# An order of steps for each engine, T products in quarters and in a bank of their own, and a scan state added back by an identity product

## The chip, the cores and the metric

The kernel runs on one core of a Trainium2 chip. The metric is the device time of one execution in microseconds (us), as the median of several runs. The core has five engines that take their instructions in written order and wait for each other by semaphores: TensorE (PE, matrix products), VectorE (DVE), ScalarE (ACT), GpSimd (POOL) and SyncE (SP, which here only starts transfers).

## The reference

Eight sequences of 256 tokens with 128 features go through one layer: layer norm, a delta-rule attention with four heads of 32, and a mixture of eight experts of which two are chosen for each token. Cut to what matters:

```python
q, k, v = (silu(short_conv(x @ W.T)) for each of the three)
beta = sigmoid(x @ Wb.T)
q, k = l2norm(q), l2norm(k);  v = v * beta;  kb = k * beta
A = where(tri, 0, -(kb @ k.T))                  # per chunk of 32 tokens
T = (I - A)^-1                                  # lower triangular, by rows
u, w = T @ v, T @ kb
for each of the 8 chunks:                       # the scan
    u_i = u - w @ S
    o   = q @ S + tril(q @ k.T) @ u_i           # "delta"
    S   = S + k.T @ u_i
short, longp = fir(v, 3 taps), fir(v, 63 taps)
p = softmax(gelu([x, stats of (short, longp, delta, v)] @ w1 + b1) @ w2 ...)   # the gating
x = x + rmsnorm(sum(p_i * path_i)) @ Wo.T
s = softmax(layernorm(x) @ Wg);  two best experts of eight
x = x + sum(score * (silu(h @ W11) * (h @ W12)) @ W2)
```

## The kernel before, in words

Tokens are worked on in four pairs of sequences (p = 0 to 3, 512 tokens each). For every pair there are these parts, each cut into named steps:

- Convolution and projection of q and k on PE (`conv`, four parts, L609), beta (`beta`, L621), SiLU on ScalarE (L937, L941), transposes and norms on VectorE and a power on GpSimd (`rn`, L456).
- Scores `g` in two halves (L557, from the tile `taps_room`, in which normalised keys and queries lie after the start) and their masks on VectorE. The masked blocks go out to DRAM (`blocks_out`, L352) and come back turned; GpSimd inverts 16x16 blocks (`inv`, L468 to L477; pair 0 does it on VectorE), and the result goes through DRAM again (`blocks_in`, L363, L368).
- The T products on PE, each 64 products of 32x32 through the helper at L557: `t16` (reads `a_off_t`), `t32` (reads `y_sb`), and `w` (reads `kb`). Between them ScalarE and VectorE copy or add. All three write PSUM bank 7.
- The scan: steps u(n) and s(n) for n = 0 to 7. PE's u step gives u_i in bank 4, ScalarE copies it (L1086), PE's s step adds to the state, which stays in bank 3 over the whole scan, and makes the outputs in bank 2; ScalarE copies the state (L1095). Behind the last, `delta` copies the outputs (L1031).
- The gating: means and variances of the four paths, hidden products (`hx`, L784, on x; `hs`, L790, on the statistics), logits (L798), softmax, mix, output product (`out`, L807), layer norm (its square on ScalarE at L1072, its root on GpSimd at L531), router (L849) and ranks, and position products (L771 to L777). The last of these, `out`, `x2t`, `router` and `pos`, use bank 7 too, as do the expert steps `x` and `ft`.
- For pairs 0 to 2 the experts are routed: GpSimd scatters rows to DRAM by slot, SP fetches them in four chunks (`xg`), and eight units of two tiles follow: `x` (transpose of rows, L722), `gv` (gate and value, L735), `si` and `fu` (SiLU and product), `ft` (transposes of the fused rows, L746), `fe`, `dn` (L761). Pair 3 runs all experts densely (L668, L697).

One list, PLAN, holds all steps. Every engine walks through this same list and does those steps that it has a part in. A scan of a pair is 32 slots long; its 16 steps stand at every second slot, and a table, BESIDE, says which step of which other pair stands in which slot: gating and slots of the pair before, experts of the pair before that, and scores, inverse, T and convolution of the pairs behind. So during scan 3 the experts of pair 1 run, and behind it the gating of pair 3 together with the experts of pair 2, and last the dense experts of pair 3. Steps of one slot stand in the same order on all engines.

PE's waits for a bank go through this helper, which waits for the reader of the step that had the bank last:

```python
def bank_of(bank, name, value):
    if held_by[bank] is not None:
        pe.wait_ge(s[held_by[bank][0]], held_by[bank][1])
    held_by[bank] = (name, value)
    return ps[bank]
```

## Time and profile before

| what | us |
|---|---|
| median of 3 runs (451.19 to 455.9) | 453.41 |
| the profiled execution | 454.55 |
| its span, from the first to the last instruction | 452.8 |
| PE busy | 329.3 |
| VectorE busy | 252.4 |
| ScalarE busy | 154.6 |
| GpSimd busy | 140.7 |

The span is what the trace can be cut into; the rest of the profiled execution lies around it. Busy times of different engines overlap. In a timeline row the first number is the start, the second the time to the end of the last instruction that the row holds, and the brackets say how long the engine stood before it and what ended that. An f32 product counts as two or more records, so that 64 products of 32x32 show as 128 in a row. "issue" is a wait for which the profile shows no releaser.

### The profile page before, as it was taken

To read this page: it belongs to the slowest core of one execution; us is meant where nothing else is said; L and a number is where in the kernel's file an instruction comes from. 1 tells how busy PE (TensorE), PEld (TensorE's weight loads), DVE (VectorE), ACT (ScalarE), POOL (GpSimd) and SP (SyncE) were. 2 spreads that over 40 slices of the span, in tenths; PEclk is the share of its full clock that TensorE was granted. 3 is DMA by queue.
4 is the path that set the end of the run, shared out by engine and by line. 5 is a ranking of instruction groups with operands and counts; after the bars stand their busy time and mean duration, and the time that the engine had idled before them with its cause. 6 is when DMAs were issued, how large, how long until landed. Compare 5 with 4: busy or idle time off the path is not lost.

```text
span 452.8 us, 14317 instructions
## 1 busy us (share of the span) xinstructions
PE 329.3 (73%) x6211; PEld 243.3 (54%) x6211; DVE 252.4 (56%) x573; ACT 154.6 (34%) x279; POOL 140.7 (31%) x234
## 2 busy tenths in 40 slices
PE   7997947289457866637878885677875475768997
PEld 7445823176343434634567674446664244656886
DVE  3897611554644835854585394328667227735564
ACT  2445311111414124114553441355352174352231
POOL 4754000518700183181026326400205700203300
PEclk9999978579856968556998865699995599898999
DMA  8364140032200200221030032300101410101000
GB/s 268 120 241 62 14 117 3 1 41 95 37 4 1 40 2 1 42 73 43 25 62 25 3 71 75 99 25 25 50 25 54 120 33 23 48 23 36 29 25 23
DMA packets 57548, 23.81 MB, mean 53 GB/s; under 512 B 36624, under 2 KB 54800, under 8 KB 57360
## 3 DMA queue, kind: packets, MB, share of 16 engines
q1 hardware_dynamic: 54368, 18.45, 16.3%
q0 software_dynamic: 1536, 3.15, 2.3%
q10 hardware_dynamic: 1584, 1.31, 0.9%
q8 instruction: 50, 0.82, 0.7%
q14 instruction: 10, 0.08, 0.1%
HBM read 13.40 MB, written 9.50 MB: 51 GB/s over the span
## 4 chain that ended last, share of the span: by engine, by line
PE 47%; DVE 19%; issue 12%; DMA 7%; ACT 7%; POOL 6%; SPq 1%; DVEq 0%; POOLq 0%; ACTq 0%
PE psum L557 9%; PE psum L735 5%; PE psum L668 4%; PE psum L761 4%; PE psum L609 3%; PE psum L784 3%; PE psum L589 3%; PE psum L697 3%; PE psum L746 2%; PE psum L798 2%; DVE toep_room L1501 2%; PE psum L790 2%; DMA t<-t_d 2%; DMA a_d<-a_hc 2%; POOL xg_d L497 2%
## 5 line engine op out<-in xcount | busy, mean ns | idle before, releaser
L497 POOL DMA_INDIRECT xg_d<-cen,slots x24 | 23.5, 979 | 42.5 <-DVE slots L1359 34.5
L456 POOL TENSOR_TENSOR rn<-ss,mh 128x16 f32<-128x16 f32 x8 | 23.1, 2907 | 42.3 <-DVE ss L1198 42.3
L746 PE MATMUL psum<-ident,v_room 128*128 128x128 f32 x90 | 15.3, 291 | 25.8 <-DVE v_room L1395 8.2
L761 PE MATMUL psum<-w_sb,v_room 128*128 x180 | 30.5, 321 | 0.6 <-ACT v_room L1005 0.6
L1395 DVE TENSOR_TENSOR v_room<-toep_room,psum 128x512 f32<-128x512 f32 (+1 forms) x24 | 15.6, 651 | 27.0 <-ACT toep_room L998 26.6
L507 POOL DMA_INDIRECT back<-yg_d,slots x24 | 22.9, 954 | 24.3 <-DMA yg_d<-yg 15.4
L761 PEld LDWEIGHTS psum<-w_sb,v_room 128*128 128x128 f32 x180 | 27.7, 229 | 3.2 <-issue 1.6
L487 POOL TENSOR_TENSOR g<-gm,mh 128x16 f32<-128x16 f32 x4 | 11.8, 2939 | 50.5 <-DVE gm L1514 50.3
L461 POOL TENSOR_TENSOR a_off_t<-a_t,off_up 128x512 f32<-128x512 f32 x4 | 6.0, 1494 | 66.8 <-DVE a_t L1239 66.8
L746 PEld LDWEIGHTS psum<-ident,v_room 128*128 128x128 f32 x90 | 9.7, 144 | 31.5 <-issue 9.3
L1005 ACT ACTIVATE v_room<-psum 128x512 f32<-128x512 f32 (+1 forms) x24 | 13.7, 570 | 33.9 <-PE psum L746 33.9
L557 PE MATMUL psum<-v_hc,toep_room 32*32 32x64 f32 x768 | 23.3, 282 | 1.5 <-DVE v_hc L1173 1.5
L609 PE MATMUL psum<-xnp,wqc 128*128 128x512 f32 x32 | 20.0, 762 | 5.4 <-ACT kf L937 5.4
L557 PEld LDWEIGHTS psum<-v_hc,toep_room 32*32 32x32 f32 x768 | 20.5, 121 | 5.4 <-issue 3.0
L998 ACT ACTIVATE toep_room<-psum 128x512 f32<-128x512 f32 (+1 forms) x24 | 13.7, 570 | 22.9 <-PE psum L735 22.8
L1040 ACT ACTIVATE psq<-toep_room 128x512 f32<-128x512 f32 x16 | 10.1, 629 | 28.9 <-DVE toep_room L1461 26.6
L1095 ACT ACTIVATE s_sb<-psum 128x64 f32<-128x64 f32 x28 | 6.2, 222 | 40.0 <-PE psum L557 39.8
L557 PEld LDWEIGHTS psum<-vb,t_t 32*32 32x32 f32 x512 | 10.5, 120 | 15.7 <-issue 15.2
L986 ACT ACTIVATE toep_room<-psum 128x512 f32<-128x512 f32 x16 | 9.6, 598 | 27.6 <-PE psum L668 24.9
L557 PE MATMUL psum<-vb,t_t 32*32 32x32 f32 x512 | 13.8, 212 | 6.5 <-ACT s_sb L1095 5.8
L1421 DVE TENSOR_TENSOR v_room<-toep_room,psum 128x512 f32<-128x512 f32 x16 | 10.9, 686 | 13.1 <-PE psum L668 11.8
L557 PE MATMUL psum<-taps_room 32*32 32x64 f32 x512 | 10.5, 239 | 9.6 <-issue 8.1
(260 smaller groups left out, 900.2 us busy)
## 6 DMA issues: line engine op xcount, KB each, us to landing
xg<-xg_d SPq DMA_DIRECT2D x12, 256.0 KB, 3.4
xg_d<-t SPq DMA_DIRECT2D x2, 1024.0 KB, 8.5
toep_room<-in_toep SPq DMA_DIRECT2D x1, 1536.0 KB, 11.9
yg_d<-wvc SPq DMA_DIRECT2D x6, 256.0 KB, 2.3
a_d<-a_hc SPq DMA_DIRECT2D x4, 256.0 KB, 3.8
t<-t_d SPq DMA_DIRECT2D x4, 256.0 KB, 3.4
v_room<-in_w SPq DMA_DIRECT2D x1, 1024.0 KB, 7.2
v_room<-in_w ACTq DMA_DIRECT2D x1, 1024.0 KB, 5.5
```

Source lines behind the costliest of these rows:

```text
L456: pool.tensor_tensor(rn[:, a, :], ss[:, a, :], mh[:, 0:M], ALU.pow).then_inc(s["rn_ready"], 1)
L497: pool.indirect_dma_start(xg_d[b % 2][:, :], to, cen2[:, j, :], None).then_inc(s["scattered"], 16)
L507: pool.indirect_dma_start(back[:, k, j, :], None, yg_d[c % 2][:, :], of).then_inc(s["gathered"], 16)
L557: ins = pe.matmul(bank[q, col:col + n], lhs(q), rhs(q), skip_group_check=True, **kw)
L609: ins = pe.matmul(ps[bank][:, :], w[:, k, :], xnp[:, bass.ds(u * 2, 2), k:k + L], start=(k == 0), stop=(k == 3))
L668: ins = pe.matmul(bank[:, :], a[cols].bitcast(F32R), c[:, :].bitcast(F32R), start=(k == 0), stop=(k == 2))
L735: ins = pe.matmul(bank[:, :], a.bitcast(F32R), w[:, at].bitcast(F32R), start=(k == 0), stop=(k == 2))
L746: ins = pe.transpose(bank[:, at:at + P], gfu[:, i % 2, tile % 2, P * f:P * f + P], ident[:, :])
L761: ins = pe.matmul(ps[Y_BANK[k]][:, P * (tile % CHUNK):P * (tile % CHUNK) + P], gfu_t[:, i % 2, at:at + P], w2_cols[:, of], start=(f == 0), ...
L998: act.activation(sg[:, i % 2, :].rearrange("p (a f) -> p a f", a=2)[:, 0:n, :], psum[:, 5:5 + n, 0:FF], ACT.Silu).then_inc(s["gsil"], 1)
L1005: act.activation(gfu_t[:, i % 2, 0:n], ps[YB][:, 0:n], ACT.Copy).then_inc(s["fe_ready"], 1)
L1395: dve.tensor_tensor(gfu[:, i % 2, 0:n, :], sg[:, i % 2, :].rearrange("p (a f) -> p a f", a=2)[:, 0:n, :], psum[:, 5:5 + n, FF:2 * FF], ALU ...
```

## The change

PLAN, BESIDE and the functions that build them are gone. In their place stands ORDER, a table written out with one list of steps for each engine; the lists hold the same steps, but two engines need no longer agree on the order. Beside it:

- `t16`, `t32` and `w` become four steps each, of 16 of the 64 products; only the first quarter waits. They, and `out`, `x2t`, `router` and `pos`, use bank 3 (TB). Bank 7 keeps logits, `x` and `ft`.
- The state of the scan no longer stays in a bank. u and s share bank 4. For n > 0 an s step starts with a product of the identity with the copied state, which puts the old state back, and adds to that.
- u(0) waits for T (`t32_ready`) and not for w; u(1) waits for w.
- beta has two buffers, and keys times beta (`kb`) is a step of its own. q and k share one SiLU buffer (`qkf`), so the SiLU of q waits for the transpose of k.
- The two steps that loaded ScalarE's tables by hand ahead of GELU and exp are gone; they load where they are needed.

```diff
-SLOTS = 4 * NC
-BESIDE = [
...
-PLAN = BEFORE + [item for p in range(NPAIR) for item in scan_of(p)] + BEHIND + [("store", LAST, 0)]
+ORDER = {
...
+    "POOL": """
+        rn:1:0 off:1:0 inv:1:0 inv:1:1 inv:1:2 rn:2:0 mix_root:0:0 off:2:0 ln_root:0:0 inv:2:0 inv:2:1 inv:2:2 rn:3:0
...
+def steps_of(engine):
+    for step in ORDER[engine].split():
+        what, p, i = step.split(":")
+        yield what, int(p), int(i)
...
-        beta = sb("beta", M, C)
+        beta_two = [sb(f"beta_{k}", M, C) for k in range(2)]
...
+        SCAN, OUTPUTS = ps[4], ps[2]
+        u_ps, s_ps = (SCAN[:, 2 * DH * k:2 * DH * k + 2 * DH] for k in range(2))
...
-            for what, p, i in PLAN:
-                if what in steps:
-                    steps[what](p, i)
+            for what, p, i in steps_of("PE"):
+                steps[what](p, i)
...
-            def t32(p, _):
+            def t32(p, part):
                 held()
-                bank = bank_of(YB, "t32_ready", p + 1)
-                pe.wait_ge(s["y_ready"], p + 1)
-                pe.wait_ge(s["t16t_ready"], p + 1)
-                chunks(range(M), lambda m: bank, 32, lambda q, m: y_sb[q, m, :],
+                if part == 0:
+                    bank_of(TB, "t32_ready", p + 1)
+                    pe.wait_ge(s["y_ready"], p + 1)
+                    pe.wait_ge(s["t16t_ready"], p + 1)
+                chunks(quarter(part), lambda m: ps[TB], 32, lambda q, m: y_sb[q, m, :],
                        lambda q, m: t16_t[q, m, :]).then_inc(s["t32_done"], 1)
...
             def scan_u(p, n):
                 if n == 0:
-                    pe.wait_ge(s["w_ready"], p + 1)
+                    pe.wait_ge(s["t32_ready"], p + 1)
                     pe.wait_ge(s["vb_ready"], p + 1)
                 else:
                     pe.wait_ge(s_ready[n - 1], p + 1)
+                if n == 1:
+                    pe.wait_ge(s["w_ready"], p + 1)
...
             def scan_s(p, n):
                 if n < NC - 1:
+                    if n:
+                        pe.matmul(s_ps, ident[:, :], s_sb[:, :, :].rearrange("p k d -> p (k d)"), start=True, stop=False,
+                                  skip_group_check=True)
                     for k in range(2):
                         m = k * NC + n
-                        ins = heads(ps[3], DH * k, DH, lambda q: kn[q, m, :], lambda q: u_sb[q, k, :],
-                                    start=(n == 0 and k == 0), stop=(n == NC - 2))
+                        ins = heads(s_ps, DH * k, DH, lambda q: kn[q, m, :], lambda q: u_sb[q, k, :],
+                                    start=(n == 0), stop=True)
```

The order on PE in the first scan, before: `vb,t_t` with `s_sb,wneg_t` are a u step, `u_sb,kn` begins an s step, and `taps_room 32x64` are scores of the next pair.

```order
L557 MATMUL psum<-u_sb,kn 32x32 x8
L557 MATMUL psum<-u_sb,attn 32x32 x8
L557 MATMUL psum<-vb,t_t 32x32 x4
L557 MATMUL psum<-s_sb,wneg_t 32x32 x4
L557 MATMUL psum<-vb,t_t 32x32 x4
L557 MATMUL psum<-s_sb,wneg_t 32x32 x4
L557 MATMUL psum<-taps_room 32x64 x64
L557 MATMUL psum<-u_sb,kn 32x32 x8
```

And in the changed kernel, PE from its s(0,4) on; the line numbers are four lower there, and L884 is the identity product.

```order
L884 MATMUL psum<-s_sb,ident 128x64
L553 MATMUL psum<-u_sb,kn 32x32 x8
L553 MATMUL psum<-s_sb,taps_room 32x32 x4
L553 MATMUL psum<-u_sb,attn 32x32 x4
L553 MATMUL psum<-s_sb,taps_room 32x32 x4
L553 MATMUL psum<-u_sb,attn 32x32 x4
L553 MATMUL psum<-taps_room 32x64 x32
L553 MATMUL psum<-vb,t_t 32x32 x4
```

Both halves of the scores stood behind u(0,1); the first now stands behind s(0,4), and the second behind u(0,6).

PE at the end of scan 3, before: the outputs of the last step, then the rows of pair 2 (`xg`), the hidden product of pair 3 and the first unit of pair 2.

```order
L557 MATMUL psum<-s_sb,taps_room 32x32 x4
L557 MATMUL psum<-u_sb,attn 32x32 x4
L722 MATMUL psum<-ident,xg 128x128 x4
L708 TENSOR_LOAD words x2
L784 MATMUL psum<-xnp,late_sb 128x512 x2
L735 REGISTER_ALU
L735 ISA
L735 MATMUL psum<-w_hi,x_hi 128x512
```

The same place on PE in the changed kernel, where the units are still those of pair 1.

```order
L553 MATMUL psum<-s_sb,taps_room 32x32 x4
L553 MATMUL psum<-u_sb,attn 32x32 x4
L767 MATMUL psum<-picked,tri 128x32
L769 MATMUL psum<-picked,ones 128x24
L769 MATMUL psum<-picked,ones 128x16
L769 MATMUL psum<-picked,ones 128x8
L773 MATMUL psum<-picked,ones 128x8 x4
L742 MATMUL psum<-ident,v_room 128x128 x4
L780 MATMUL psum<-xnp,late_sb 128x512
L731 REGISTER_ALU
L731 ISA
L731 MATMUL psum<-w_hi,x_hi 128x512
```

The position products of pair 2 moved behind the scan, and between them and the rows of pair 2 there now stand four and a half units of pair 1.

ScalarE in the middle of scan 1, before: `u_sb` and `s_sb` are the copies of u(n) and of the state (here from u(1,3) on), `psq<-cen` is the square of pair 0's layer norm, `qf`, `tb` and `qk_sq` belong to pair 3, and `x2t` to the router of pair 0.

```order
L1086 ACTIVATE u_sb<-psum 128x64
L1095 ACTIVATE s_sb<-psum 128x64
L941 ACTIVATE qf<-psum 128x512
L1086 ACTIVATE u_sb<-psum 128x64
L1072 ACTIVATE psq<-cen 128x512
L1095 ACTIVATE s_sb<-psum 128x64
L954 ACTIVATE tb<-psum 128x512
L945 ACTIVATE qk_sq<-qk_hc 128x1024
L1076 ACTIVATE x2t<-psum 128x512
```

ScalarE in the changed kernel from u(1,2) on; `qkf` is the SiLU of the keys of pair 3, and `psq<-toep_room` are squares of the paths of pair 1.

```order
L1095 ACTIVATE u_sb<-psum 128x64
L1081 ACTIVATE psq<-cen 128x512
L945 ACTIVATE qkf<-psum 128x512
L1049 ACTIVATE psq<-toep_room 128x512 x2
L1104 ACTIVATE s_sb<-psum 128x64
L1095 ACTIVATE u_sb<-psum 128x64
L1085 ACTIVATE x2t<-psum 128x512
L1104 ACTIVATE s_sb<-psum 128x64
```

The square moved from behind u(1,4) to behind u(1,2), ahead of the copy of the state s(1,2). On GpSimd the whole inverse of pair 2 now stands behind the root of the same layer norm, of which a part stood ahead of that root before.

## Rows read from the trace of the kernel before

**Rows 1.** The page, part 1: busy us, share of the span, instructions

```profile
PE 329.3 (73%) x6211; PEld 243.3 (54%) x6211; DVE 252.4 (56%) x573; ACT 154.6 (34%) x279; POOL 140.7 (31%) x234
```

**Rows 2.** Windows: stretch, length, busy PE PEld DVE ACT POOL, PEclk, DMA share, GB/s

```profile
82.40:124.30 41.90, 26.91 (x917) 19.58 (x915) 22.82 (x33) 8.54 (x21) 25.28 (x35) 0.79 0.23 47
124.30:139.00 14.70, 7.49 (x433) 6.64 (x433) 5.38 (x10) 2.08 (x5) 0.00 (x0) 0.50 0.01 3
139.00:197.40 58.40, 39.46 (x871) 24.81 (x869) 38.33 (x92) 17.39 (x37) 20.84 (x39) 0.70 0.13 21
197.40:207.60 10.20, 6.03 (x296) 5.24 (x296) 2.43 (x4) 1.19 (x2) 7.87 (x5) 0.50 0.26 76
207.60:287.50 79.90, 60.46 (x1308) 46.96 (x1310) 45.60 (x105) 32.90 (x62) 28.75 (x47) 0.80 0.21 48
287.50:349.40 61.90, 46.92 (x788) 35.25 (x787) 39.79 (x100) 29.73 (x58) 11.06 (x11) 0.89 0.13 38
349.40:408.60 59.20, 37.90 (x184) 27.99 (x185) 27.43 (x58) 25.81 (x40) 14.24 (x13) 0.85 0.17 50
408.60:452.80 44.20, 39.43 (x224) 34.27 (x223) 25.29 (x69) 10.06 (x17) 7.66 (x8) 0.94 0.10 29
```

**Rows 3.** Timeline of PE in scan 0: start, us, line, tiles, count, idle before

```profile
89.63 1.93 PE L557 MATMUL psum<-taps_room 32*32 32x64 f32 x64 [7.19 <-issue]
```

**Rows 4.** Timeline of SP's queue: pair 1's blocks out and back

```profile
95.09 0.36 SPq L352 DMA_DIRECT2D a_d<-a_hc  x1
...
119.70 0.37 SPq L368 DMA_DIRECT2D t<-t_d  x1
```

**Rows 5.** Timeline of POOL: three steps of the inverse of pair 1

```profile
107.49 2.26 POOL L475 TENSOR_TENSOR prod<-a_it,t_it 128x50 f32<-128x50 f32 x1
109.82 0.28 POOL L477 TENSOR_TENSOR t_it<-t_it,prod 128x50 f32<-128x50 f32 x1
...
116.14 0.22 POOL L477 TENSOR_TENSOR t_it<-t_it,prod 128x14 f32<-128x14 f32 x1
```

**Rows 6.** Timeline of PE: a filter block, a scan step, the first T product

```profile
103.42 0.84 PE L557 MATMUL psum<-v_hc,toep_room 32*32 32x64 f32 x24
...
120.05 0.23 PE L557 MATMUL psum<-vb,t_t 32*32 32x32 f32 x5 [2.83 <-ACT s_sb L1095]
...
122.80 0.33 PE L557 MATMUL psum<-vb,t_t 32*32 32x32 f32 x8 [0.48 <-ACT s_sb L1095]
...
124.30 1.92 PE L557 MATMUL psum<-t,a_off_t 32*32 32x32 f32 x127 [0.85 <-DMA t<-t_d]
127.73 0.21 PE L557 MATMUL psum<-t,a_off_t 32*32 32x32 f32 x1 [1.50 <-issue]
```

**Rows 7.** Timeline of ACT: pair 0's delta, and its layer norm's square

```profile
133.07 0.60 ACT L1031 ACTIVATE delta_hc<-psum 128x512 f32<-128x512 f32 x1 [4.51 <-PE psum L557]
...
172.88 0.63 ACT L1072 ACTIVATE psq<-cen 128x512 f32<-128x512 f32 x1
```

**Rows 8.** Timeline of PE later: T of pair 2, positions and rows of pair 2

```profile
197.39 1.61 PE L557 MATMUL psum<-t_t,y_sb 32*32 32x32 f32 x93 [4.99 <-DVE t_t L1531]
...
337.16 0.38 PE L771 MATMUL psum<-picked,tri 128*128 128x32 f32 x2 [1.78 <-DVE picked L1337]
...
356.79 1.08 PE L722 MATMUL psum<-ident,xg 128*128 128x128 f32 x4 [7.41 <-DMA xg<-xg_d]
```

**Rows 9.** Timeline of DVE: the second split of weights

```profile
107.31 2.29 DVE L1590 TENSOR_TENSOR w_lo<-v_room,w_hi 128x2048 fp32r<-128x2048 f32 x1
```

**Rows 10.** Groups by form, PE: hidden products and logits; busy, mean ns, idle before

```profile
L784 PE MATMUL psum<-xnp,late_sb 128*128 128x512 f32 x16 | 14.8, 1084 | 0.0
...
L790 PE MATMUL psum<-stats_t,late_sb 128*128 128x512 f32 x16 | 8.1, 628 | 0.0
...
L798 PE MATMUL psum<-hm,w2e 128*128 128x512 f32 x16 | 7.9, 618 | 3.2 <-DVE gx_lo L1387 3.2
```

**Rows 11.** The page, part 5: transposes of the fused rows

```profile
L746 PE MATMUL psum<-ident,v_room 128*128 128x128 f32 x90 | 15.3, 291 | 25.8 <-DVE v_room L1395 8.2
```

254 lines of the change are left out of this document (133 added, 121 removed).

## The prediction

> **What bounds the kernel now.** I read the page first. TensorE (PE) is the busiest engine, 329.3 of 452.8 us, 73% of the span, and no other engine passes 56% [rows 1]. [...] I cut the span at the places where the work changes: up to 124.3 the first scan with the wait for the second pair's inverse; to 139.0 the T products of pair 1; to 197.4 scan 1; to 207.6 the rest of T for pair 2; to 287.5 scan 2; to 349.4 scan 3; to 408.6 the experts of pair 2 beside the gating of pair 3; then the dense feed-forward of pair 3. PE is busy for 39.4 of 44.2 us in the last stretch and for only 264.6 of the 370.4 us in all eight: 105.8 us idle, 101 of them ahead of the dense part. So it is order, and not PE's work, that sets the time: PE takes its instructions in one written order and stands while the next one waits.
>
> The timeline shows where. In scan 0 PE stands 7.19 us at the scores of pair 1 [rows 3], though the next scan step, queued behind them, needs nothing of them. The path that then decides runs from the masked scores through DRAM, the inverse on GpSimd and DRAM again: the blocks leave at 95.09 [rows 4], GpSimd's last step starts at 116.14 [rows 5], and the first T product starts at 124.30 [rows 6]. Only behind two T products does PE reach the last output of scan 0, so its copy (delta) is at 133.07 and the gating of pair 0 begins there; the square of its second layer norm is at 172.88 [rows 7]. Later PE stands 4.99 us for a transpose that VectorE holds behind gating work, and 7.41 us for rows that the scatter has just brought [rows 8].
>
> **The change part by part.** All times below are of the profiled execution: span 452.8, 454.55 in all, so 1.75 around the span; the median of the runs is 453.41, 1.1 lower.
>
> (a) Scan 0 is no longer held. Its step takes 2.75 us, from 120.05 to 122.80 [rows 6]. In the new order a 0.84 us block of the long filter [rows 6] stands in each of a step's two gaps, and I take 3.1 for a step. The first half of the scores now stands behind s(0,4) and the second behind u(0,6): from 82.4, where u(0,1) ends in both, 3.5 steps give 93.3 for the first half instead of 89.63, and the second, with 1.9 for the first and 1.5 more steps, starts near 100. With 1.9 for that half and 0.8 for its masks the blocks leave near 102.5, some 7 us later than 95.09. Against that, GpSimd's step at 107.49 took 2.26 us where the next took 0.28, while VectorE's 2.29 us split of weights ran [rows 5, 9]; in the new order that split is in front of the masks, so 2 us come back. T of pair 1 starts at 129.3, 5 later; bounds 0 and 8. But scan 0 has ended near 106, so the gating of pair 0 starts some 26 us earlier, and its hidden products and logits, 7.7 us of PE per pair (14.8, 8.1 and 7.9 over four pairs) [rows 10], fall into the wait for T.
>
> (b) T to scan 1. The 14.7 us stretch holds three products, one after another [rows 2]. The third (w) now follows u(1,0): minus a third, 4.9; a half of scores comes in, plus 1.9 [rows 3]. 129.3 + 14.7 - 4.9 + 1.9 = 141.0.
>
> (c) Scan 1. 39.5 us busy in 58.4 [rows 2]. Out go one T product (1.9) and the 7.7 of pair 0; in come w and half the scores (3.0) and six identity products. Rows show no such product; the nearest has the same 128x128 weights and 32 columns: 0.38 us for its two records [rows 8]. With 64 columns it is between nothing (hidden in the wait for ScalarE's copy) and 0.76 (the lower clock); I take 0.38, 2.3 per scan. Busy 35.2. Idle was 18.9, largely waits on the gating, now 26 us ahead; I take 6 and keep 18.9 as the other end. 141.0 + 41.2 = 182.2.
>
> (d) T of pair 2, in bank 3, which nothing else of the scan holds: hidden products 3.7, two products 9.8, w 4.9, 1 for the statistics product that stands in the addition's wait: scan 2 starts at 201.6, before 207.6. Splitting in quarters saves nothing where the quarters follow one another, as in pairs 0 to 2.
>
> (e) Scan 2, with experts of pair 0. Busy 60.5 of 79.9 [rows 2]; out 5.7 (pair 1's hidden products), in 7.7 (pair 2's) and 2.3: 64.8. Idle was 19.4. The largest named wait on this path is the transposes of the fused rows, 25.8 us in the run, behind VectorE [rows 11]: they stood straight behind the product whose result they turn, and now a scan step or other expert's work lies between. I take 10 idle: 276.4.
>
> (f) Scan 3. Four and a half of the eight units of pair 1's experts move behind it. One unit costs PE (37.9 - 7.7 - 2.5)/8 = 3.5 us by the stretch before the dense part, 2.5 being my estimate for the small gating products [rows 2, 10]. 46.9 - 7.7 - 15.8 + 2.3 = 25.7, and 6 idle of 15: scan 3 ends at 308.1 instead of 349.4.
>
> (g) To the dense part. The moved units fill what was the 7.41 us wait. From the position products (337.16) to the first rows of pair 2 (356.79) took 19.6 us [rows 8]: rows at 328.2. Then eight units: 3.5 each if PE never waits, 6.5 as before ((408.6 - 356.79)/8); I take 5.0, since a unit's products wait for SiLU and product of the last: 368.2.
>
> (h) Dense part 44.2, its order nearly full before: span 412.4, time 414.2.
>
> The second buffer for beta and the key product as a step of its own cost no instruction; they let beta of the next pair be written before v times beta of this one is done. Bank 3 and the scan's one bank cost the identity products and nothing else.
>
> One rule speaks for a cost that I left out. In the row, a T product runs 127 matmuls and then PE has 1.50 us of "issue" before the last [rows 6]: its 256 instructions (128 weight loads, 128 matmuls) take 3.4 us, 75 per us. The Trainium skill, "Runtime: NRT & Kernel Launch", section "Instruction fetch mechanics", says that instructions arrive in blocks of 256 and that fetching is hidden because issue is slower. By that rule the gap is something else and a denser order pays nothing. If the gap is the supply of instructions, scan 0 with its filter blocks (some 260 per step) needs 3.5 us for a step instead of 3.1, 3 us over seven steps, inside the range.
>
> **The rivals.**
> 1. *The order helps half as much.* The waits change owner: each engine's own order ties it to times of the others, and every late one stops all behind it. For it: VectorE has 45.6 us of work in 79.9 and GpSimd 28.8 in scan 2 [rows 2], so no engine is free enough to absorb lateness. Against: most waits name work that now stands much earlier. Half of the idle I removed comes back (13 + 9 + 9, half is 16) and the unit goes from 5.0 to 5.75 (6): 436.
> 2. *PE becomes full.* Idle 3, 5 and 3 in the scans, unit 4.25: 414 - 11 - 6 = 397. For it: 94% of the highest clock and 89% busy in the dense part [rows 2]; a PE that never stands might also keep the higher clock in T, where 0.50 (1.2 of 2.4 GHz) is granted now. Against: the chain of the gating is one long series of small steps.
> 3. *Slower: scan 1 hangs on the gating.* ScalarE's new order puts the square of pair 0's layer norm and the SiLU of pair 3 ahead of the copy of the state s(1,2). In before that square is at 172.88 [rows 7], when the scan is at its fifth step. If the gating gains little, the scan stands at its third copy until then; 5.5 more steps at 5.1 us (41.2 over eight) bring its end to 201, scan 2 to 220.4, and stretches of the old length (79.9 + 61.9 + 59.2 + 44.2) end at 465.6, 467 with the rest. It decides from the point where the square comes after about 158 us; I expect it near 149. GpSimd's inverse of pair 2, now behind the same layer norm's root, pulls the same way.
> 4. *No change*: idle as before in every scan (+31) and units at 6.5 (+12), 457; a little less of both lands within 1% of before. For it: a plan of order removes no dependency. Against: the two longest waits named above are of PE's own order.
>
> **How the numbers follow.** Forecast (405 to 428) 0.50; rival 1 (428 to 449) 0.24; rival 2 (below 405) 0.06; within 1% of before, which is what a measurement can tell from no change, 0.08; slower 0.12. Faster by over 1%: 0.80. The range goes from rival 2 to just over the edge of no change, 396 to 451. Most of what it leaves out is on the slow side.
>
> **What would show it.** Right: the first half of pair 1's scores starts after 92 with no long wait and the delta of pair 0 is copied before 110; T of pair 1 starts between 124 and 132; the square of pair 0's layer norm before 158; scan 3 ends before 320; the expert rows of pair 2 find PE at work; the dense part takes 43 to 46. Wrong: PE idle in the seven stretches ahead of the dense part still near 100, ScalarE's state copies waiting on VectorE in scan 1, or a dense part that starts after 395.

## The result, and the profile of the changed kernel

The changed kernel takes 384.05 us (median of 4 runs, 381.43 to 384.74) where the kernel before took 454.65 beside it (4 runs, 451.19 to 456.96): ratio 0.8442, 95% interval 0.8371 to 0.8513, so 15.6% less. The forecast was 414 with a range of 396 to 451. The direction was right; the time lies 12 us below the range, and the gain is 71 us where 40 were forecast. Some executions of a kernel come out over 1.5% above its fastest; the ratios here leave them out, the medians do not.

The profiled execution has a span of 381.6 us. The page, part 1, answers to [rows 1]:

```profile
PE 316.4 (83%) x6259; PEld 239.4 (63%) x6259; DVE 249.7 (65%) x573; ACT 151.2 (40%) x269; POOL 140.6 (37%) x234
```

PE does the same products as before and the identity products too, yet it is busy for 13 us less, and idle for 65.2 us instead of 123.5. Busy time by stretch, to be read against [rows 2] line by line (stretch, length, busy PE PEld DVE ACT POOL, PEclk, DMA share, GB/s). The cuts are at the same places of the work but for the first, which is 82.40 us in both: there u(0,1) had just ended before, and in the changed kernel it had ended 4.2 us earlier. In order: scan 0 with the wait for the inverse; T of pair 1; scan 1; T of pair 2; scan 2 with T of pair 3; scan 3; up to the dense part; the dense part.

```profile
82.40:129.67 47.27, 36.19 (x816) 23.36 (x817) 25.90 (x49) 14.28 (x27) 13.95 (x33) 0.68 0.13 19
129.67:139.31 9.64, 6.06 (x357) 5.85 (x361) 9.29 (x16) 1.75 (x3) 8.03 (x3) 0.50 0.02 4
139.31:171.94 32.63, 26.56 (x830) 19.46 (x821) 23.05 (x62) 11.41 (x27) 17.65 (x34) 0.87 0.19 28
171.94:184.89 12.95, 10.43 (x409) 6.42 (x410) 7.90 (x14) 4.97 (x7) 8.83 (x9) 0.88 0.15 44
184.89:251.45 66.56, 57.72 (x1319) 44.52 (x1317) 50.51 (x122) 32.99 (x62) 24.77 (x41) 0.90 0.22 49
251.45:284.66 33.21, 27.25 (x687) 23.36 (x685) 21.06 (x51) 15.54 (x37) 12.23 (x10) 0.85 0.26 74
284.66:340.46 55.80, 46.50 (x279) 37.44 (x271) 33.56 (x81) 29.46 (x47) 19.52 (x18) 0.97 0.25 70
340.46:381.60 41.14, 37.69 (x230) 32.95 (x229) 25.41 (x70) 11.73 (x20) 7.64 (x8) 1.00 0.11 31
```

Scan 0 got longer: from ScalarE's copy of u(0,1) to the start of T it takes 51.4 us (78.30 to 129.67) where it took 41.8. So did T of pair 2, from 10.2 to 13.0 us, but it now holds its first product too, which stood in scan 1, and the hidden products of pair 1. All others got shorter: T of pair 1 from 14.7 to 9.6, scan 1 from 58.4 to 32.6, scan 2 from 79.9 to 66.6, scan 3 from 61.9 to 33.2, the experts behind it from 59.2 to 55.8 with four and a half units more, the dense part from 44.2 to 41.1. The copy of u(0,1), in the kernel before and in the changed one:

```profile
82.50 0.22 ACT L1086 ACTIVATE u_sb<-psum 128x64 f32<-128x64 f32 x1 [0.85 <-PE psum L557]
```

```profile
78.30 0.22 ACT L1095 ACTIVATE u_sb<-psum 128x64 f32<-128x64 f32 x1 [0.79 <-PE psum L553]
```

In the column PEclk (the granted clock as a share of 2.4 GHz) scan 0 fell from 0.79 to 0.68, scan 1 rose from 0.70 to 0.87, T of pair 2 from 0.50 to 0.88, scan 2 from 0.80 to 0.90.

Three places of PE's timeline. The first half of the scores follows the outputs of a scan step with no wait, where [rows 3] had 7.19 us. T of pair 1 still waits for DRAM, and behind its second product stands a gap of 1.50 us like that of [rows 6]. In T of pair 2 wide products stand in front and between, and the first T product runs its 128 records in 1.55 us with no gap.

```profile
95.43 1.94 PE L553 MATMUL psum<-taps_room 32*32 32x64 f32 x64
...
129.67 1.93 PE L553 MATMUL psum<-t,a_off_t 32*32 32x32 f32 x128 [4.63 <-DMA t<-t_d]
133.69 1.93 PE L553 MATMUL psum<-t_t,y_sb 32*32 32x32 f32 x128 [2.08 <-DVE t_t L1544]
137.11 1.93 PE L553 MATMUL psum<-taps_room 32*32 32x64 f32 x64 [1.50 <-issue]
...
172.30 3.28 PE L780 MATMUL psum<-xnp,late_sb 128*128 128x512 f32 x4 [0.41 <-issue]
175.51 1.55 PE L553 MATMUL psum<-t,a_off_t 32*32 32x32 f32 x128
177.98 0.45 PE L553 MATMUL psum<-t_t,y_sb 32*32 32x32 f32 x31 [0.92 <-ACT y_sb L1072]
179.31 1.28 PE L553 MATMUL psum<-t_t,y_sb 32*32 32x32 f32 x97 [0.88 <-issue]
180.51 1.99 PE L786 MATMUL psum<-stats_t,late_sb 128*128 128x512 f32 x4
...
306.56 1.06 PE L718 MATMUL psum<-ident,xg 128*128 128x128 f32 x4
340.46 0.48 PE L664 MATMUL psum<-x_hi,w_hi 128*128 128x512 f32 x1
```

The row at 306.56, the first rows of pair 2, stands without the 7.41 us wait of [rows 8]; eight units lie between it and the dense part at 340.46, 4.24 us each. ScalarE's copy of pair 0's outputs and the square of its layer norm, which answer to [rows 7]:

```profile
110.50 0.60 ACT L1040 ACTIVATE delta_hc<-psum 128x512 f32<-128x512 f32 x1 [3.96 <-PE psum L553]
150.25 0.62 ACT L1081 ACTIVATE psq<-cen 128x512 f32<-128x512 f32 x1
```

And three groups (busy, mean ns, idle before): the transposes of the fused rows, which answer to [rows 11], the identity product, and the hidden products, which answer to [rows 10]:

```profile
L742 PE MATMUL psum<-ident,v_room 128*128 128x128 f32 x90 | 14.5, 281 | 2.4 <-ACT v_room L1014 2.0 <-DVE v_room L1408 0.4
L884 PE MATMUL psum<-s_sb,ident 128*128 128x64 f32 x48 | 12.2, 348 | 1.4 <-ACT u_sb L1095 1.4
L780 PE MATMUL psum<-xnp,late_sb 128*128 128x512 f32 x16 | 9.4, 704 | 1.1 <-ACT yg L1026 0.7 <-issue 0.4
```

The transposes wait 2.4 us instead of 25.8. A hidden product's record takes 704 ns where it took 1084: the same instruction on the same data.

### The profile page after: what moved, and what is told of

Its sections match the earlier page's. It is cut to its first block, busy times and chain, and to the rows that moved or that the text cites. A ratio compares the mean times of both kernels' runs of the same rounds, so it can differ in the third digit from the quotient of the medians.

```text
span 381.6 us, 14408 instructions
## 1 busy us (share of the span) xinstructions
PE 316.4 (83%) x6259; PEld 239.4 (63%) x6259; DVE 249.7 (65%) x573; ACT 151.2 (40%) x269; POOL 140.6 (37%) x234
## 4 chain that ended last, share of the span: by engine, by line
PE 57%; DVE 12%; issue 10%; DMA 7%; POOL 6%; ACT 5%; SPq 0%; DVEq 0%; POOLq 0%; ACTq 0%
PE psum L553 16%; PE psum L605 7%; PE psum L664 6%; PE psum L731 5%; PE psum L585 4%; PE psum L693 3%; PE psum L757 2%; PE psum L786 2%; PE psum L884 2%; POOL xg_d L494 2%; PE psum L794 2%; POOL back L504 2%; PE psum L718 1%; PE psum L780 1%; PE psum L742 1%
## 5 line engine op out<-in xcount | busy, mean ns | idle before, releaser
L494 POOL DMA_INDIRECT xg_d<-cen,slots x24 | 25.3, 1054 | 40.9 <-DVE slots L1372 32.6
L1408 DVE TENSOR_TENSOR v_room<-toep_room,psum 128x512 f32<-128x512 f32 (+1 forms) x24 | 15.6, 650 | 21.2 <-ACT toep_room L1007 19.6
L757 PE MATMUL psum<-w_sb,v_room 128*128 x180 | 26.1, 290 | 2.5 <-ACT v_room L1014 2.5
L757 PEld LDWEIGHTS psum<-w_sb,v_room 128*128 128x128 f32 x180 | 23.8, 200 | 4.7 <-issue 3.6
L1007 ACT ACTIVATE toep_room<-psum 128x512 f32<-128x512 f32 (+1 forms) x24 | 13.7, 570 | 20.1 <-PE psum L731 19.9
L553 PE MATMUL psum<-vb,t_t 32*32 32x32 f32 x512 | 15.0, 214 | 4.9 <-ACT s_sb L1104 3.1
L553 PEld LDWEIGHTS psum<-vb,t_t 32*32 32x32 f32 x512 | 11.6, 122 | 10.9 <-issue 10.3
L605 PE MATMUL psum<-xnp,wkc 128*128 128x512 f32 x32 | 17.1, 671 | 1.0 <-DVE wbe L1171 1.0
L553 PE MATMUL psum<-s_sb,taps_room 32*32 32x32 f32 x448 | 13.8, 217 | 4.7 <-issue 3.3
L1095 ACT ACTIVATE u_sb<-psum 128x64 f32<-128x64 f32 x32 | 7.1, 221 | 25.5 <-PE psum L553 25.4
L553 PE MATMUL psum<-u_sb,attn 32*32 32x32 f32 x512 | 15.5, 213 | 2.0 <-issue 2.0
L605 PE MATMUL psum<-xnp,wqc 128*128 128x512 f32 x32 | 16.9, 665 | 0.0
```

What stands on the lines that cost most here:

```text
L494: pool.indirect_dma_start(xg_d[b % 2][:, :], to, cen2[:, j, :], None).then_inc(s["scattered"], 16)
L553: ins = pe.matmul(bank[q, col:col + n], lhs(q), rhs(q), skip_group_check=True, **kw)
L605: ins = pe.matmul(ps[bank][:, :], w[:, k, :], xnp[:, bass.ds(u * 2, 2), k:k + L], start=(k == 0), stop=(k == 3))
L757: ins = pe.matmul(ps[Y_BANK[k]][:, P * (tile % CHUNK):P * (tile % CHUNK) + P], gfu_t[:, i % 2, at:at + P], w2_cols[:, of], start=(f == 0), ...
L1007: act.activation(sg[:, i % 2, :].rearrange("p (a f) -> p a f", a=2)[:, 0:n, :], psum[:, 5:5 + n, 0:FF], ACT.Silu).then_inc(s["gsil"], 1)
L1408: dve.tensor_tensor(gfu[:, i % 2, 0:n, :], sg[:, i % 2, :].rearrange("p (a f) -> p a f", a=2)[:, 0:n, :], psum[:, 5:5 + n, FF:2 * FF], ALU ...
```

## The experiments

All times are medians of the runs beside the kernel before on the same chip (447 to 459 us there); a ratio is to that, with its 95% interval. e1 to e4 ran side by side on one chip, and so did e5 to e8, e9 to e12, e13 to e15, and e16 with e17; from one of these groups to another only ratios can be compared.

### The order or the other parts?

**e1**: the changed kernel with the common list in place of the table.

```diff
-ORDER = {
...
+ORDER = {engine: the steps of PLAN that the engine has, in PLAN's order; quarters in a row, "kb" behind "norm"}
```

> All parts of the change (bank 3 for T, quarters, identity product, two buffers for beta, u(0) ahead of w) with one difference: every engine walks through the common list of the kernel before, quarters one behind another, the key product behind its norm. Theory A (the order makes the gain, the other parts only allow it): 440 to 460 us, PE idle for about 115 us of the span and a granted clock near 0.82, as before. Rival B (the parts pay by themselves, above all u(0) ahead of w and T in a bank that no other step holds): 400 to 430 us, with the T stretches of pairs 1 and 2 some 5 us shorter each.

Measured: 453.69 us, ratio 1.0061 (1.0016 to 1.0106), PE busy 325.4 of a span of 445.3 in its profile, so 120 us idle. Theory A: a bank of their own for T, quarters, an identity product, two buffers for beta and u(0) ahead of w save nothing by themselves; the time is that of the kernel before within about one per cent.

**e11** takes away one of them under the new order: the bank. For that the four quarters of a T product stand together, which by itself changes nothing that can be told (e12, below).

```diff
-        GATE, VALUE, YB, QB, TB, HIDDEN, LAST_HALF = (5, 0), (6, 1), 7, 1, 3, (0, 1), 2
+        GATE, VALUE, YB, QB, TB, HIDDEN, LAST_HALF = (5, 0), (6, 1), 7, 1, 7, (0, 1), 2
...
-            return (4, 2, TB, YB)[e % 4]
+            return (4, 2, 3, YB)[e % 4]
...
 DVE
-router:1:0 stats:2:0 x:0:3
+x:0:3 router:1:0 stats:2:0
```

> The changed kernel with T products, out, x2t, router and positions back in bank 7, which logits, the rows and the fused rows use; for that the four quarters stand together, and VectorE's low rows of pair 0's last chunk one step earlier. Theory A (the order makes the gain, a bank of their own is what lets it run): each change of owner now waits for the last reader, some 0.8 us at x2t, router, positions and out of two pairs and at T of pairs 2 and 3, 5 to 12 us more than the run beside it. Rival (what stands in between hides the hand-over): within 2 us of it.

Measured: 400.79 us where the changed kernel (e9, below) took 386.41 beside it; ratio 0.8873 (0.8828 to 0.8919) against 0.8535 (0.8482 to 0.8588). So 14 us, more than expected. In the profiles the copies of u(2,7) and u(3,0) lie 46.5 us apart instead of 36.8. Between scans 2 and 3 the steps of both kinds now take turns in bank 7, and PE stands at one change of owner after another: rows wait for the reader of x2t, positions for that of the logits (lb), fused rows for those of the positions (spot), of T's first product (y_sb) and of its second (t_t):

```profile
224.98 0.66 PE L719 MATMUL psum<-ident,xg 128*128 128x128 f32 x4 [0.69 <-ACT x2t L1086]
239.64 0.41 PE L768 MATMUL psum<-picked,tri 128*128 128x32 f32 x2 [1.58 <-DVE lb L1495]
243.16 1.12 PE L743 MATMUL psum<-ident,v_room 128*128 128x128 f32 x4 [1.31 <-DVE spot L1365]
254.33 0.66 PE L743 MATMUL psum<-ident,v_room 128*128 128x128 f32 x4 [1.18 <-ACT y_sb L1073]
260.02 0.44 PE L743 MATMUL psum<-ident,v_room 128*128 128x128 f32 x2 [0.69 <-DVE t_t L1558]
```

In the common order all parts together are worth nothing; in the new one the bank alone is worth 14 us. It is part of what lets the order run. The second buffer for beta and u(0) ahead of w were not taken away under the new order, so what they are worth there is not known.

**e9** (the changed kernel again), **e12** (quarters together) and **e10** (no identity product, so that the old state is missing from the sum and the outputs are wrong) ran beside it.

```diff
 PE (e12)
-w:1:0 s:1:0 w:1:1 w:1:2 w:1:3
+w:1:0 w:1:1 w:1:2 w:1:3 s:1:0
...
-t16:3:0 dn:0:4 dn:0:5 t16:3:1 t16:3:2 t16:3:3 ft:0:6 t32:3:0 gv:0:7 t32:3:1
+t16:3:0 t16:3:1 t16:3:2 t16:3:3 dn:0:4 dn:0:5 ft:0:6 t32:3:0 t32:3:1 t32:3:2 t32:3:3 gv:0:7
```

```diff
 scan_s (e10)
-                    if n:
-                        pe.matmul(s_ps, ident[:, :], s_sb[:, :, :].rearrange("p k d -> p (k d)"), start=True, stop=False,
-                                  skip_group_check=True)
```

> The changed kernel itself, beside the three that follow, so that differences of 1% can be told. All theories: 382 to 386 us.

> The changed kernel with the four quarters of every T product one behind another: only w of pair 1 and the first two products of pair 3 change. The forecast said that quarters save nothing in pairs 0 to 2, but the first state step of pair 1 stands between the quarters of w there: 0 to 1 us. In pair 3 two products of the experts fill in while instructions arrive: up to 2 us. Expected 0 to 3 us more than the run beside it.

> The changed kernel without the identity product: the old state is left out of the sum, so that each step's state is only what it adds. 24 products less. By the forecast's 0.38 us each, all on the path: 9 us less, 375. By the spacing in the trace of the changed kernel (the next record starts 0.25 us later at the high clock, 0.6 at the low one), with PE 82 to 87% busy in the scans: 5 to 8 us less than the run beside it. Rival (hidden in the wait for ScalarE's copy of u): 0 to 2 us less.

Measured: e9 386.41 us (381.5 to 386.69), e12 385.07 (383.4 to 386.7), e10 384.53 (381.77 to 390.85). The quarters give nothing that can be told. Without the identity product the median is 2 us lower and the span of the one profile 3.5 (384.7 and 381.2), although PE's busy time falls from 321.3 to 309.1; the intervals of the ratios (0.8459 to 0.8575 for e10, 0.8482 to 0.8588 for e9) overlap, so that its cost is a few us at most and may be nothing. In these two profiles the scans 1, 2 and 3, from ScalarE's copy of u(0) to that of u(7), get shorter by 2.1, 3.8 and 3.3 us (from 33.5, 29.5 and 32.6): there the product is on the path, much as forecast (2.3). But from u(7) of scan 2 to u(0) of scan 3 e10 takes 41.5 instead of 36.8 us and gives scan 2's part back. PE is idle there for 8.5 us instead of 4.6: 1.7 us more stand behind the layer norm's root, which GpSimd takes, and some 2.5 more are gaps in T of pair 3 for which the profile shows no releaser. Whether every execution of e10 does that, one profile does not show.

### Does each stretch pay for itself?

**e2, e3, e4, e15** change from one order to the other at the first step of scan 2 or of scan 3: what each engine can do before that step in the first order, then the steps that are left in the second.

```diff
+done = what each engine has done in the first order when PE stands at "u:2:0" (e2, e3) or "u:3:0" (e4, e15)
+ORDER[engine] = done[engine] + [step for step in second[engine] if step not in done[engine]]
```

> The changed kernel up to the first step of scan 2, behind that the steps that are left in the common order of the kernel before. Theory A1 (each stretch pays for itself): scan 2 starts near 185 as in the changed kernel, and from there to the end it takes 245 us as in the kernel before (452.8 less 207.6): span 430, time 432. Rival C (a stretch only pays because the next one takes up what comes early; otherwise it is given back): above 442. Rival D (what comes early from scans 0 and 1 lets the common order wait less): below 420.

> The common order of the kernel before up to the first step of scan 2, behind that the order of the changed kernel. Theory A1: scan 2 starts near 207, and from there it takes 197 us as in the changed kernel (381.6 less 184.9): span 404, time 407. Rival C: the new order behind waits for the gating of pairs 0 and 1, which comes later here: above 420, with PE idle in scan 2 above 16 us instead of 8.8.

> The changed kernel up to the first step of scan 3, behind that the common order. Theory A1: scan 3 starts near 251 and from there to the end it takes 165 us as in the kernel before: span 417, time 419; so 35 of the 70 us stand behind the start of scan 3. Rival C: above 430. Rival D: below 408.

> The common order of the kernel before up to the first step of scan 3, behind that the order of the changed kernel. If the gains of the stretches add: scan 3 starts near 287, from there to the end it takes 130 us as in the changed kernel (381.6 less 251.5): span 417, time 420, and with e4 (419.8) the two halves give 31 and 34 of the 66 us between the two kernels. If they hang together: above 430.

| | order up to the cut, behind it | expected if each pays | measured | ratio |
|---|---|---|---|---|
| e2 | new to scan 2, common | 432 | 438.29 (430.74 to 440.43) | none |
| e3 | common to scan 2, new | 407 | 406.99 | 0.9017 (0.8959 to 0.9075) |
| e4 | new to scan 3, common | 419 | 419.77 | 0.9341 (0.9297 to 0.9385) |
| e15 | common to scan 3, new | 420 | 436.75 | 0.9676 (0.9618 to 0.9735) |

e3 and e4 came out at the sum within 1 us. The four runs of e2 reach from 430.74, which is the sum, to 440.43, too far apart to say whether it comes out there. In e15 most of the gain behind its cut is gone, and the timelines of ScalarE and PE say where it went: in the new order ScalarE squares the mix of pair 2 (psq<-oh) ahead of the copy of u(3,0). Here the gating of pair 2 has not begun when scan 3 is due, so PE does its hidden products and logits first (283.98 to 293.14), the square waits 6.53 us for VectorE, and PE's s(3,0) stands 9.03 us behind it.

```profile
301.65 0.63 ACT L1070 ACTIVATE psq<-oh 128x512 f32<-128x512 f32 x1 [6.53 <-DVE oh L1522]
302.19 0.20 ACT L1097 ACTIVATE u_sb<-psum 128x64 f32<-128x64 f32 x1
```

```profile
302.49 0.44 PE L555 MATMUL psum<-u_sb,kn 32*32 32x32 f32 x16 [9.03 <-issue]
```

e4 gives 31 us and e15 gives 14, each to the kernel before beside it; the whole change gave 65 beside e9 and 71 in the first comparison. So 20 us or more come only with both. Rival C holds for scan 3: its order pays because the gating of pair 2 already stands inside scan 2.

### What made PE's products shorter?

Theory K: PE's products take about half their time where PE was kept at wide work; rival S: the supply of instructions or a partner sets their time, and the granted clock only goes along. **e5** puts wide products that nobody reads into three of the waits of the kernel before; **e6** into the wait ahead of T in the changed kernel; **e7** into its scan 0.

```diff
+            def keep_at_work(n, bank):
+                pe.wait_ge(s["long_ready"], 4)
+                for _ in range(n):
+                    pe.matmul(ps[bank][:, :], ident[:, :], xnp[:, 0:2, KS:KS + L], start=True, stop=True)
...
+e5, PLAN of before: 4 ahead of ("conv", 3, 2), 3 ahead of ("pos", 0, 0), 5 ahead of ("t32", 2, 0), bank 6
+e6, PE: 8 ahead of t16:1:0, bank 6
+e7, PE: 1 behind each of s:0:0 to s:0:6, bank 7, waiting for v_silu instead of long_ready
```

> The kernel before with twelve wide products (128x512, the identity with the input, into bank 6, which nobody reads) in three of PE's longest waits of scan 1 and T of pair 2: four ahead of the third part of the convolution of pair 3 (waited 5.4 us), three ahead of the position products of pair 0 (3.3 us), five ahead of the second T product of pair 2 (5.0 us). Theory K (the size was missed because PE's work itself takes half the time where PE was kept at wide work, and the forecast took its durations from before): the wide part of the convolution behind the first wait takes 2.0 us instead of 3.8, the second and third T product of pair 2 take near 2.5 us each instead of 3.4 to 4.9, the hidden product behind them 2.0 instead of 3.8; scan 2 starts 4 to 8 us earlier, the time is 443 to 448. Rival S (these durations are set by the supply of instructions or by the partners, and the granted clock only goes along): the same durations as before within 0.3 us, time 449 to 456.

> The changed kernel with eight such wide products in the wait of 4.6 us ahead of the first T product of pair 1. Theory K: granted clock 1.0 instead of 0.50 in that T stretch, the first product without its long last gap, the scores of pair 2 in 1.1 us instead of 1.9; u(1,0) is copied near 136.5 instead of 139.3; time 380 to 382. Rival S: T products stay at 3.4 us each with their gaps of 1.5 us, copy at 139 or later, time 384 to 386.

> The changed kernel with one such wide product (0.5 us) behind each of the first seven s steps of scan 0, where the granted clock is 0.50 and PE is busy for 24 of 28 us. Theory K: clock near 1.0, filter blocks in 0.45 to 0.6 us instead of 0.87, the copies of u(1) and u(7) of scan 0 stand 22 to 25 us apart instead of 28.0 although 3 us of work were added; T of pair 1 starts near 126, time 381 to 384. Rival S (260 instructions in a step are the limit, at some 75 per us): the step stays at 3.5 us or more, 28 to 31 us for the six, with longer gaps for which the profile shows no releaser; time 384 to 388.

e5 measured 449.0 us, ratio 0.9953 (0.9919 to 0.9987). PE's timeline (the added products are those that read xnp and ident):

```profile
154.07 3.70 PE L898 MATMUL psum<-xnp,ident 128*128 128x512 f32 x8
159.51 1.99 PE L611 MATMUL psum<-xnp,wqc 128*128 128x512 f32 x4 [1.74 <-ACT kf L944]
190.20 5.74 PE L898 MATMUL psum<-xnp,ident 128*128 128x512 f32 x10
195.88 1.83 PE L559 MATMUL psum<-t_t,y_sb 32*32 32x32 f32 x128
198.77 0.47 PE L559 MATMUL psum<-t_t,kb 32*32 32x32 f32 x35 [0.76 <-DVE t_t L1551]
199.91 1.49 PE L559 MATMUL psum<-t_t,kb 32*32 32x32 f32 x93 [0.66 <-issue]
```

The convolution behind the first group takes 1.99 us at a granted clock of 1.00; in the kernel before, behind its 5.37 us wait, the same four records took 3.78 at 0.50. For wide products K holds. The second T product of pair 2 runs 128 records in 1.83 us with no gap behind 5.74 us of wide work, where [rows 8] had 93 records, and in the product behind it (w, the last two rows) a gap comes back. Of what PE saved nothing reached scan 2: the output product behind the convolution now waits 3.19 us for VectorE (o_t) where it waited 0.72, the rows of pair 0 ahead of u(2,0) wait 2.93 us for their DMA where they waited 0.70 for ScalarE, and the copy of u(2,0) stands at 205.9 instead of 208.2 in a profile whose u(0,0) already stood 2.7 us earlier. So a shorter product is worth nothing where the next wait takes it up; it needs the order.

e6 measured 388.31 us, ratio 0.8637 (0.8580 to 0.8693; e9 has 0.8535): the 16 records took 7.03 us, so T started at 133.23 instead of 129.67, later than what it saved (1.4 us of this stood already ahead of the added products). The granted clock from 133.23 to 137.27 was 1.00 instead of 0.50, and the copy of u(1,0) came 8.4 us behind the start instead of 9.6. The first product lost its last gap. Inside the second a gap of 1.14 us stayed although the granted clock was 1.00, so of the 2.8 us that K had for this stretch 1.2 came:

```profile
126.27 7.03 PE L906 MATMUL psum<-xnp,ident 128*128 128x512 f32 x16
133.23 1.34 PE L555 MATMUL psum<-t,a_off_t 32*32 32x32 f32 x128
135.49 0.64 PE L555 MATMUL psum<-t_t,y_sb 32*32 32x32 f32 x53 [0.92 <-ACT y_sb L1079]
137.27 0.87 PE L555 MATMUL psum<-t_t,y_sb 32*32 32x32 f32 x75 [1.14 <-issue]
```

e7 measured 381.43 us, ratio 0.8484 (0.8400 to 0.8569), not to be told from the changed kernel. The same 3.51 us of scan 0, of the changed kernel and of e7:

```profile
89.25:92.76 3.51, 3.49 (x142) 3.01 (x137) 3.48 (x4) 0.45 (x3) 0.00 (x0) 0.50 0.03 7
```

```profile
89.25:92.76 3.51, 3.51 (x132) 2.47 (x132) 3.44 (x6) 0.45 (x2) 0.00 (x0) 1.00 0.02 5
```

At a granted clock of 0.50 PE took 279 instructions (142 products, 137 weight loads), at 1.00 it took 264: 79 and 75 per us. From u(1) to u(7) scan 0 took 30.2 us instead of 28.0. That is what S had expected (28 to 31) and not what K had (22 to 25). But both took the added product at 0.5 us, and it takes 1.05. One step of e7, from one added product to the next, and one of the changed kernel, from one filter block to the same block of the next step:

```profile
92.79 1.13 PE L906 MATMUL psum<-xnp,ident 128*128 128x512 f32 x2
93.84 0.84 PE L555 MATMUL psum<-v_hc,toep_room 32*32 32x64 f32 x24
...
96.48 1.13 PE L906 MATMUL psum<-xnp,ident 128*128 128x512 f32 x2
```

```profile
88.97 0.87 PE L553 MATMUL psum<-v_hc,toep_room 32*32 32x64 f32 x24
...
92.47 0.87 PE L553 MATMUL psum<-v_hc,toep_room 32*32 32x64 f32 x24
```

The same 130 records of products take 2.64 us in e7 (93.84 to 96.48) and 3.50 in the changed kernel. So the steps as a whole got no faster, but their narrow part did, and the added product took that up. Whether the higher clock made it faster, or instructions that ran ahead during the wide product, e7 does not tell: for narrow products neither K nor S is shown. Two things speak for a limit on instructions, the rate that the prediction read from a T product of before (75 per us): the rate over a whole step is about the same at either clock, and at 1.00 PE still stands up to 1.07 us in a step of e7 with no releaser. No run changed the number of narrow instructions alone.

### Could T of pair 1 come earlier?

**e8, e13, e14, e16, e17** move the scores of pair 1 forward and then, one after another, what turned out to stand in the way.

```diff
 PE
-s:0:4 g:1:0 u:0:5
-u:0:6 g:1:1 s:0:6
+s:0:2 g:1:0 and s:0:3 g:1:1 (e8); u:0:3 g:1:0 and u:0:4 g:1:1 (e13, e14, e16, e17)
-t32:1:3 g:2:0 u:1:0 w:1:0 s:1:0 w:1:1 w:1:2 w:1:3 g:2:1 u:1:1
+t32:1:3 u:1:0 w:1:0 s:1:0 w:1:1 w:1:2 w:1:3 g:2:0 and on (e13, e16)
 DVE
-kb:1:0 split:0:1 mask:1:0 centre:0:1 mask:1:1 spread:0:1 vb:1:0 tr:1:0
+kb:1:0 mask:1:0 mask:1:1 split:0:1 centre:0:1 spread:0:1 vb:1:0 tr:1:0 (e13, e14)
+kb:1:0 mask:1:0 mask:1:1 tr:1:0 split:0:1 centre:0:1 spread:0:1 vb:1:0 (e16, e17)
+t16t:1:0 behind softmax:0:0, t32_add:1:0 behind mix:0:2 (e13) or centre:1:0 (e16, e17)
 ACT
+y_out:1:0 behind qk_sq:2:0 (e13, e16, e17)
```

> The changed kernel with the scores of pair 1 earlier in scan 0: the first half behind s(2) instead of s(4), the second behind s(3) instead of u(6). Their normalised keys and queries are there at 89.5, so neither should wait long. The blocks of pair 1 leave near 97 instead of 104.3, T can start near 123 to 125 instead of 129.7. Theory A2 (the start of T(1) sets what follows): VectorE's transpose for the second T product stands behind the mixing of pair 0 and ends near 133, so at most 1 to 3 us are gained: 381 to 384. Rival G (the gating of pair 0, not T, sets scan 1): 384 to 386, and scan 1 longer by what T was earlier.

> Only the first half of e13: scores of pair 1 behind u(3) and u(4), both masks ahead of the split of weights. The blocks of pair 1 leave near 97 to 99 instead of 104.3, so T is loaded near 123 and its first product starts at 125; but the transpose for the second product stands where it stood on VectorE and ends near 133: 0 to 2 us less than the changed kernel, 383 to 386.

> The changed kernel with T of pair 1 freed on every engine: scores of pair 1 behind u(3) and u(4) of scan 0; on VectorE both masks ahead of the second split of weights and of the mean of the long path; the transpose for T behind the softmax of pair 0 and the addition for T behind its mixing; on ScalarE the copy of the first T product ahead of the square of the mix; on PE the scores of pair 2 behind w of pair 1. T of pair 1 can start at 125 (PE is at the convolution of pair 2 until then) instead of 129.7, and u(1,0) at 134 instead of 139.3. If T sets scan 1: 5 us less than the changed kernel, 379 to 382. If the gating of pair 0 sets it (its output product, layer norm and positions come no earlier): scan 1 gets longer by what T gained, 384 to 387.

> As e13, and on VectorE the transposed blocks of pair 1 ahead of the product of values and beta (which waits for the last u step of scan 0), the addition for T behind the mean of pair 1's short path, and on PE the scores of pair 2 around u(1,1). T of pair 1 starts near 126 (PE is at the convolution of pair 2 until then), u(1,0) near 135 instead of 139.3 and u(1,1) near 142 instead of 146. If T sets scan 1: 381 to 383, 3 to 5 us below the changed kernel beside which e9 was measured (386.4). If VectorE sets it, which is busy for 9.3 of 9.6 us in the T stretch of pair 1: scan 1 ends no earlier, 385 to 388.

> As e16 with PE's order behind T of pair 1 as in the changed kernel (the scores of pair 2 ahead of u(1,0) and behind w). If T sets scan 1: 382 to 385. If VectorE sets it: the scores of pair 2 wait for its norms until 137 as before, u(1,0) stays near 139, 385 to 388.

| | time | ratio | T of pair 1 starts | u(1,0) copied |
|---|---|---|---|---|
| e9 (changed kernel) | 386.41 | 0.8535 (0.8482 to 0.8588) | 129.7 | 139.4 |
| e8 | 386.71 | 0.8575 (0.8502 to 0.8649) | 130.8 | 142.2 |
| e14 | 387.11 | 0.8537 (0.8474 to 0.8599) | 130.1 | 142.1 |
| e13 | 389.08 | 0.8597 (0.8540 to 0.8654) | 129.0 | 140.6 |
| e17 | 384.55 | 0.8539 (0.8479 to 0.8600) | 125.2 | 139.7 |
| e16 | 382.85 | 0.8544 (0.8486 to 0.8602) | 123.9 | 134.1 |

In e8 the blocks left later than before, at 106.20 instead of 104.28: on VectorE the mean of the long path stands between the two masks, and it waited 10.46 us for the copy of the long filter, whose last blocks PE now did later. In e13 the blocks left at 97.92, but GpSimd's step ahead of the inverse reads their transpose, which on VectorE stands behind the product of values and beta, and that waits for the last u step of scan 0:

```profile
104.35 0.69 DVE L1474 TENSOR_REDUCE pmean<-long_hc 128x16 f32<-128x512 f32 x1 [10.46 <-ACT long_hc L984]
```

```profile
108.35 0.69 DVE L1549 TENSOR_TENSOR vb<-v_hc,beta 128x512 f32<-128x512 f32 x1 [1.42 <-PE psum L554]
108.96 0.70 DVE L1252 STREAM_TRANSPOSE a_t<-a_hc 128x512 f32<-128x512 f32 x1
```

```profile
109.74 1.27 POOL L458 TENSOR_TENSOR a_off_t<-a_t,off_up 128x512 f32<-128x512 f32 x1 [24.14 <-DVE a_t L1252]
```

Only e16 has T and u(1,0) 5 to 6 us earlier, and in its profile all that follows keeps that (span 378.4 where e17, on the same chip, has 383.6). The medians of the two lie 1.7 us apart with overlapping runs, and against the kernel before e16 stands where the changed kernel does. So it cannot be said that e16 beats the changed kernel.

## Why the forecast missed, step by step

| step | forecast | measured | difference in its length |
|---|---|---|---|
| (a) T of pair 1 starts | 129.3 | 129.67 | +0.4 |
| (b) u(1,0) | 141.0 | 139.31 | -2.1 |
| (c) scan 1 ends | 182.2 | 171.94 | -8.6 |
| (d) scan 2 starts | 201.6 | 184.89 | -6.4 |
| (e) scan 3 starts | 276.4 | 251.45 | -8.2 |
| (f) scan 3 ends | 308.1 | 284.66 | +1.5 |
| (g) dense part starts | 368.2 | 340.46 | -4.3 |
| (h) span | 412.4 | 381.60 | -3.1 |

**What held, and what held by luck.** The order moves PE's waits, not its work (e1). (a) came out within half a us, but by errors that cancel. The forecast let u(0,1) end at 82.4 in both kernels and took 3.1 us for a step. In the changed kernel u(0,1) is copied 4.2 us earlier, and from there to the first half of the scores it takes 17.1 us where 3.5 steps were to take 10.9. So that half came at 95.43 with no wait (93.3 forecast), the second at 101.76 (100), and the blocks left at 104.28 (102.5). The path from there to T then took 25.4 us (29.2 before) where 26.8 were forecast: with the inverse undisturbed by the split of weights 2.5 us came back instead of 2, and the last loads took 1.4 us less. The delta of pair 0 is copied at 110.50, half a us past the bound that the prediction set, and the square of its layer norm at 150.25 (149 forecast). The idle time of PE was forecast at 6, 10 and 6 us for scans 1, 2 and 3; by the windows it is 6.1, 8.8 and 6.0. No row gave the size of these three; they were taken, so that they fit is luck in part.

**The term that failed is PE's busy time**: the sum took each product's duration from the kernel before. Its PE total was 329.3 and 9.2 for the identity products, 338.5; measured were 316.4. That is 22 of the 31 us by which the span was missed; the other 9 are idle time. In (c) the forecast had 35.2 busy and the trace has 26.56. Of the 8.6 us, 5.4 are the same convolution, output, router and position products at a higher granted clock; two of those groups in scan 1 of before, then of after:

```profile
L609 PE MATMUL psum<-xnp,wqc 128*128 128x512 f32 x8 | 6.8, 998 | 5.4 <-ACT kf L937 5.4
L807 PE MATMUL psum<-late_sb,o_t 128*128 128x128 f32 x8 | 2.0, 438 | 0.7 <-DVE o_t L1520 0.7
```

```profile
L605 PE MATMUL psum<-xnp,wqc 128*128 128x512 f32 x8 | 4.0, 618 | 0.0
L803 PE MATMUL psum<-late_sb,o_t 128*128 128x128 f32 x8 | 1.2, 288 | 0.0
```

Another 2.0 us are an error of counting: the forecast let w and half the scores of pair 2 come into scan 1 (3.0), but scan 1 of before already held both halves, so w came in (2.1) and half the scores went out (1.1). The last 1.2 are small terms. e5 shows the mechanism on the kernel before (3.78 to 1.99 us when PE does not stand ahead of it), and the profile of e10 that PE's time in the scans reaches the end of the scan. For (e) that is not enough: e10 took 12 us off PE and left the stretch from u(2,0) to u(3,0) at 67.2 us against 66.3. That the shorter products make the 8.2 us of (e) is argued from the sums, not shown; what ends last there stays open. Nor did the term err one way everywhere: in (f) PE was busy for 27.25 us where 25.7 were forecast.

(d) took 4.9 us for each T product, gap included, as a fixed price. It is not: in the changed kernel the hidden products of pair 1 stand ahead of and between the T products, and a product takes 1.8 to 2.5 us up to the start of what follows. In e5, behind wide work, the second T product of pair 2 loses its gap in the kernel before too. The same 4.9 stood in (b). (g) and (h): a unit takes 4.24 us, not 5.0, and the dense part 41.1, not 44.2 and below the 43 to 46 that were to show the prediction right, at a clock of 0.97 and 1.00 instead of 0.85 and 0.94; the rows of pair 2 came 21.9 us behind the scan instead of 20.1, but by then PE was busy with units of pair 1, as forecast.

**The rivals.** Rival 2 (PE becomes full, 397), which had a chance of 0.06, was nearest, though 13 us too high; its unit of 4.25 us is the one measured, and it named the higher clock in T without a price, but the idle time it was built on is not what came (3, 5 and 3; the trace has 6.1, 8.8 and 6.0). Rival 3 did not happen, since the square came at 150, ahead of its point of 158; but its mechanism is real: in e15 a square on ScalarE ahead of a copy of the scan cost PE 9 us. Rivals 1 and 4 had idle time come back in the scans; it did not.

**The rule that was weighed.** The prediction took 3.1 us for a step of scan 0 and kept 3.5 for the case that the gap in a T product is the supply of instructions. The shortest step took 3.5 (u(3) to u(4), 89.25 to 92.76); the six from u(1) to u(7) took 28.0, or 4.0 each with the two halves of the scores (1.94 each) taken off. So the second price was the nearer one, and still too low. The Trainium skill, "Runtime: NRT & Kernel Launch", section "Instruction fetch mechanics", has fetching hidden because the sequencer dispatches each instruction more slowly than blocks arrive. The prediction drew from it that a denser order pays nothing. That conclusion was wrong: the steps did take longer, with gaps of up to 2.60 us for which the profile shows no releaser. Whether the 75 to 79 instructions per us of these runs are a supply that falls short or the dispatch that the page names, no run here tells.

**A term that was too large the other way.** The identity product was forecast at 9 us on the path; without it e10's median is 2 us lower, which is within the scatter.

## What to carry to other kernels

When a change removes an engine's waits, do not carry the durations of its work over from the trace before: look what the same instruction takes where the engine was already busy (here four records of wide products took 1.99 us there and 3.78 behind a wait), and sum with both. An order for each engine is one table: moving a step on one engine pays only as far as every other engine's list lets it (e8, e13), a part of it can lose its gain without the rest (e15), and a resource that costs nothing in one order can be what allows another (e11). Where a stretch is many small instructions, price it from a stretch as full of them (a step of scan 0 took 4.0 us on average, not the 3.1 summed from single rows), and put wide work that has to be done anyway ahead of and between them (T of pair 2).
